# A gated cross-attention and FP4 feed-forward block: the first chunk's q stack in halves, three crossings into buffers of their own, the last tile's rounding on two engines

## The chip, the cores and the metric
One Trainium2 chip, of which one core is used. Time is device microseconds (us) of one execution. Engines are named TensorE (PE; its weight loads PEld), VectorE (DVE), ScalarE (ACT), GpSimd (POOL) and SyncE (SP, which here only issues DMAs).

## What is computed
x is 2 x 2048 tokens of width 512, the context 2 x 128 tokens of width 256; 16 heads of 32.

```
x = x + tanh(g_xattn) * attention(layernorm(x), ctx, ctx)     # Wq, Wk, Wv, Wo with biases
x = x + tanh(g_ffn) * ffn(layernorm(x))
def ffn(x):                      # inner width 1408
    return fp4_linear(silu(fp4_linear(x, w_gate)) * fp4_linear(x, w_up), w_down)
def fp4_linear(x, w):            # blocks of 16 along the last axis, for x and for w
    scale = max(|block|) / 6;  q = nearest of 0, .5, 1, 1.5, 2, 3, 4, 6 to |block| / scale
    return (sign * q * scale of x) @ (sign * q * scale of w).T
```

## The kernel before
All large matmuls are made of f16 halves: a value is split into a high and a low part (`xth`/`xtl`, `wqh`/`wql`, `qh`/`ql`) and a product is three matmuls. The tokens of the attention go in 8 chunks of 512 (`body(i)`, i = 0 to 7, in the program of each engine); the feed-forward block then goes in 32 tiles of 128 tokens. Each engine has its own hand-written order, and semaphores tie them together; nothing else orders the work.

**A chunk.** TensorE transposes the next chunk's normalised x (`transposes`, L648); ScalarE casts it (`x_high`, L912), VectorE takes the rest (`x_low`, L1135). TensorE makes the next q in 48 matmuls, 12 for each of four tiles mt (`q_product`, L670), in two banks; ScalarE writes each tile out as `qh` and `qf` (`q_out`, L952 and L954), GpSimd makes `ql` (`q_low`, L468). DMAs stack qh, ql, qh and two rows over each other in `qs` (98 rows for each head; `stack_rows`, L269), and the stacked q meets the stacked keys `ks` in 16 rounds of `max_scores` (L703), one for 128 tokens and 4 heads, between which q matmuls are put. VectorE takes each round's maxima (`maximum`, L1154) from four banks; `max_transposed` (L710) turns them, and they go into `qs` as two more rows. Then come `scores` (L766), ScalarE's exponentials (L1076) and `attend` (L780, L786), 4 heads at a time, each group waiting for VectorE's copy `o_raw` (L1169) of the group before.

**The first chunk.** Weights and x arrive, and powers of two for the scales are worked out on VectorE in small chained steps; they end in `fac_ok` (L1405). SP stacks k (L263) and, once all of q is there, q: eight DMAs for qh, while ScalarE issues four for ql. `normalised(1)` (L932) is ScalarE's, between the second and third `q_out(0, ...)`. ScalarE then issues the load of w_up (L1001, 2.8 MB), splits wo (`woh`, L1004 and L1006), prepares the bias bo (L1008 to L1012) and only then runs `q_out(1, 0)` and `q_out(1, 1)`. w_gate was loaded by one DMA (L922); `gate_maxima` (L1227) and `up_maxima` (L1232) take the block maxima of both. `wq_low` is L1383.

**The weights' units.** w_gate, w_up and w_down are quantised in 34 units of 128 x 512 (384 at a row's end), in chunks 1 to 6 (5, 6, 6, 6, 6, 5 units): load into one of six slots (`load_unit`, L290), scale on GpSimd (`unit_scaled`, L497), round with ScalarE and VectorE (L1221, L1223), scale back on GpSimd (`unit_back`, L502), split, and in the next chunk cross by a transposing DMA (`cross_unit`, L303). Units 22 and up are w_down's: they cross into their own slot, go to DRAM (`store_unit`, L309), and only then may the slot be loaded again. SP does it in `exchange(i)`, ahead of the chunk's q stack.

**A tile of the feed-forward block.** gate and up products (L1769), silu, a block quantisation of h in three parts c of 512, 512 and 384 columns: `hsn` on VectorE (L1967), `h_back` on GpSimd (L1727), the cast `h_high` on ScalarE (L1859), `h_low` on GpSimd (L1735), a transposing DMA for each part (L1690), `down` on TensorE (L1815), `result` on VectorE (L1973).

## Time and profile before
| | |
|---|---|
| median of 3 runs | 1059.99 us (1059.20 to 1061.01) |
| profiled execution, its own time | 1059.13 us |
| its span | 1057.3 us |
| TensorE busy | 1030.3 us, 97% of the span |
| VectorE, ScalarE, GpSimd busy | 87%, 43%, 51% |
| mean granted clock of TensorE | 0.995 of full speed |
| TensorE busy in the first three of 40 slices | 6, 8 and 9 tenths; 9 or more in all others |

The profile is of one execution. A row of a timeline is start, duration, engine, line, operation, destination<-sources and count, and in brackets how long the engine had stood idle before it and what released it. A 2.4 GHz clock is a granted clock of 1.00; 0.50 is 1.2 GHz.

### The profile page before, as it was taken

The numbers are of one execution on the slowest core, as the hardware profiler recorded it, in microseconds if no ns is written. First come the engines' busy times: TensorE is split into PE (matmuls) and PEld (weight loads), VectorE is DVE, ScalarE is ACT, GpSimd is POOL, SyncE is SP. The second block draws the span as 40 slices with busy tenths as digits, with TensorE's granted clock in tenths as the row PEclk, the third lists the DMA queues.
The fourth block names the chain that finished last, engine by engine and source line by source line (L and its number), as shares of the span: only waits on it lengthen the run. The fifth ranks groups of instructions, "written<-read, shape, count | busy, mean of one in ns | idle before, by whom it ended". The sixth has DMA issues, their size and how long they took to land.

```text
span 1057.3 us, 18548 instructions
## 1 busy us (share of the span) xinstructions
PE 1030.3 (97%) x6416; PEld 515.4 (49%) x6416; DVE 916.4 (87%) x1958; ACT 454.5 (43%) x754; POOL 537.2 (51%) x587
## 2 busy tenths in 40 slices
PE   6899999999999999999999999999999999999998
PEld 4445545545455544444444444444444444444443
...
GB/s 300 214 157 261 183 190 172 196 200 183 191 207 165 227 87 79 86 90 81 96 68 91 81 78 86 85 87 76 88 77 94 67 97 77 92 70 97 57 79 74
DMA packets 229404, 131.77 MB, mean 125 GB/s; under 512 B 179037, under 2 KB 196201, under 8 KB 229098
## 3 DMA queue, kind: packets, MB, share of 16 engines
...
q14 instruction: 21, 0.17, 0.1%
...
## 4 chain that ended last, share of the span: by engine, by line
PE 75%; DVE 10%; POOL 5%; issue 4%; ACT 3%; DMA 2%; ACTq 1%; SPq 0%; POOLq 0%; DVEq 0%
PE bank L1769 37%; PE bank L1815 19%; PE bank L670 5%; PE bank L752 5%; PE bank L780 2%; PE bank L703 2%; PE bank L786 2%; PE bank L766 2%; DVE nm L1154 1%; POOL ohl L472 1%; DMA xc<-in_x_dram 1%; ACT probs_out L1076 1%; POOL h L1727 1%; DVE st L1123 1%; PE bank L648 1%
## 5 line engine op out<-in xcount | busy, mean ns | idle before, releaser
L1769 PE MATMUL bank<-gate_up,qf 128*128 128x512 f16 (+1 forms) x2304 | 463.9, 361 | 0.0
L1769 PEld LDWEIGHTS bank<-gate_up,qf 128*128 128x128 f16 x2304 | 224.7, 98 | 231.2 <-issue 0.4
L1815 PE MATMUL bank<-down_w,h_across 128*128 128x512 f16 x1056 | 233.1, 379 | 2.2 <-DMA h_across<-h_parts 1.4
L1727 POOL TENSOR_TENSOR h<-h,hsn 128x512 f32<-128x512 f32 (+1 forms) x96 | 93.2, 985 | 139.8 <-DVE hsn L1967 139.8
L1815 PEld LDWEIGHTS bank<-down_w,h_across 128*128 128x128 f16 x1056 | 103.1, 98 | 124.0 <-DVE yr L1973 1.8
L1868 ACT ACTIVATE bank<-h 128x512 f32<-128x512 f32 (+1 forms) x96 | 54.3, 565 | 232.0 <-DVE h L1937 228.1
L1735 POOL TENSOR_TENSOR h_parts<-h,h_parts 128x512 f16<-128x512 f32 (+1 forms) x96 | 101.8, 1074 | 0.0
L1859 ACT CAST h_parts<-h 128x512 f16<-128x512 f32 (+1 forms) x96 | 55.9, 583 | 101.4 <-POOL h L1727 101.4
L1154 DVE TENSOR_REDUCE nm<-bank 128x4 f32<-128x512 f32 x128 | 82.6, 685 | 9.7 <-PE bank L703 9.4
L1550 POOL TENSOR_TENSOR xc<-xc,xs 128x512 f32<-128x512 f32 x32 | 33.9, 1058 | 109.9 <-DVE xc L1545 109.9
L1917 DVE TENSOR_TENSOR h<-sg,bank 128x512 f32<-128x512 f32 (+1 forms) x96 | 61.1, 636 | 26.8 <-ACT sg L1848 26.8
L752 PE MATMUL bank<-woh,ohl 128*128 128x512 f16 x256 | 82.5, 379 | 0.0
L1076 ACT ACTIVATE probs_out<-bank,small 128x512 f32<-128x512 f32 x128 | 76.8, 694 | 7.6 <-PE bank L766 7.5
L1848 ACT ACTIVATE sg<-bank,w_powers 128x512 f32<-128x512 f32 (+1 forms) x96 | 61.9, 645 | 41.8 <-PE bank L1769 41.7
L1503 POOL TENSOR_TENSOR f_lt<-f_lt,w_powers 128x1 f32<-128x1 f32 x32 | 17.3, 541 | 100.2 <-DVE f_lt L1497 100.2
L1937 DVE TENSOR_TENSOR h<-h,hrc 128x512 f32<-128x512 f32 (+1 forms) x96 | 64.0, 666 | 3.3
L1950 DVE SCALAR_TENSOR_TENSOR h<-bank,h 128x512 f32<-128x512 f32 (+1 forms) x96 | 62.1, 647 | 3.3
L1920 DVE TENSOR_REDUCE ham<-h 128x32 f32<-128x512 f32 (+1 forms) x96 | 61.6, 642 | 3.3
L1947 DVE SCALAR_TENSOR_TENSOR h<-bank,h 128x512 f32<-128x512 f32 (+1 forms) x96 | 61.3, 639 | 3.0 <-ACT bank L1868 3.0
L703 PE MATMUL bank<-ks,qs 98*128 98x128 f16 x512 | 49.9, 221 | 2.8 <-issue 2.2
L1566 POOL TENSOR_TENSOR xhl<-xc,xhl 128x512 f16<-128x512 f32 x32 | 37.0, 1157 | 25.7 <-ACT xhl L1559 25.7
L703 PEld LDWEIGHTS bank<-ks,qs 98*128 98x128 f16 x512 | 37.7, 98 | 25.3 <-issue 3.6
...
## 6 DMA issues: line engine op xcount, KB each, us to landing
...
```

Source lines behind the costliest of these rows:

```text
L703: m = mm(max_bank(i, n)[:, g * LKV:(g + 1) * LKV], qs[p][0:ROWS, h, t * P:(t + 1) * P], ks[0:ROWS, h, p, :], start=g == 0, stop=True, skip ...
L752: m = mm(bank[t % 2][:], a[:, kt, t * P:(t + 1) * P], w[:, kt, :], start=False, stop=n == 3 * KT - 1)
L1076: a.activation(pr[:, n % 8, :], bank[2 + n % 4][:], ACT.Exp, scale=cexp).then_inc(s["exp_ok"], 1)
L1154: d.tensor_reduce(nm[:, t, hg * G:(hg + 1) * G], max_bank(i, n)[:].rearrange("p (g k) -> p g k", g=G), AX.X, ALU.max, negate=True).then_in ...
L1727: g.tensor_tensor(blocks(hb[p][:, a:b]), blocks(hb[p][:, a:b]), per_block(hsn[:, a // BLK:b // BLK], WIDE[c] // BLK), ALU.mult).then_inc(s ...
L1735: g.tensor_tensor(low, hb[p][:, a:b], high, ALU.subtract).then_inc(s["hl_ok"], 1)
L1769: m = nc.tensor.matmul(bank[banks_of(i, c)[half]][:, 0:WIDE[c]], xt[:, a, :], w[:, kt, col:col + WIDE[c]], start=k == 0, stop=k == 3 * KT - 1)
L1815: m = mm(out_bank(i)[:], across(ft, h, i), w[:, ft, :], start=ft == 0 and n == 0, stop=ft == FT - 1 and n == 2)
L1848: nc.scalar.activation(sg[c % 2][:, 0:WIDE[c]], bank[banks_of(i, c)[0]][:, 0:WIDE[c]], ACT.Silu, scale=cgu).then_inc(s["sg_ok"], 1)
L1920: d.tensor_reduce(ham[:, a // BLK:b // BLK], blocks(hb[p][:, a:b]), AX.X, ALU.max, apply_absolute_value=True).then_inc(s["hred"], 1)
L1937: d.tensor_tensor(blocks(hb[p][:, a:b]), blocks(hb[p][:, a:b]), per_block(hrc[:, ba:bb], bb - ba), ALU.mult).then_inc(s["ha_ok"], 1)
L1950: d.scalar_tensor_tensor(hb[p][:, a:b], hm[:, 0:WIDE[c]], GRID_MIN, hb[p][:, a:b], ALU.max, ALU.subtract).then_inc(s["hq_ok"], 1)
```

## The change
The first chunk's q goes into the stack in two halves of heads: heads 0 to 7 need only tiles 0 and 1 of q and have a semaphore of their own, `qs_half`; SP issues all of that half (the ql rows too), the other half is shared between SP and ScalarE. The first chunk's 16 rounds of `max_scores` run heads first, so that the first eight need the first half only, and eight q matmuls stand ahead of them instead of 16. The load of w_up, and SP's load of the third x chunk, come behind the stack. w_gate comes in two DMAs. `normalise(1)` and `gate_maxima(0, 5)` stand on VectorE ahead of `x_low(1)`; `norm_stats(1)` on GpSimd behind two `q_low`; `v_product(0)` on TensorE ahead of `transposes(1)`. Units 22, 26 and 27 cross into two buffers made from `w_maxima`, widened, so their slots are loaded again at once. `bo_sel` and `zero` move within `aux`. In the last two chunks `residual(i, 0)` stands behind a transposition. In the last tile VectorE does `h_back` of part 0 and `h_low` of part 1.

```diff
@@ -90,7 +90,10 @@
-        am = sb("w_maxima", [P, 2 * FT * XB + KT * FB], f32, ph)
+        PAD = 1024 - 2 * FT * XB
+        am_all = sb("w_maxima", [P, PAD + 2 * FT * XB + KT * FB], f32, ph)
+        am = am_all[:, PAD:]
+        down_across = [am_all[:, 512 * n:512 * n + 512].bitcast(f16) for n in range(2)]
...
@@ -190,6 +194,9 @@
+        def stacked(i):
+            return STACK * (i // 2 + 1) - (16 if i % 2 == 0 else 0)
...
@@ -214,6 +221,7 @@
+        scratch = {2 * FT: 0, units[5][3].u: 0, units[5][4].u: 1}
@@ -231,6 +239,9 @@
+        def token_and_heads(i, n):
+            return divmod(n, HG) if i >= 1 else (n % TC, n // TC)
...
@@ -289,14 +300,22 @@
+                def landed(w):
+
+                    if w.u in scratch:
+                        return down_across[scratch[w.u]][:, 0:2 * w.width]
+                    return raw[w.slot][:].bitcast(f16)[:, 0:2 * w.width]
...
                     sp.wait_ge(s["w_lo"], w.u + 1)
+                    if w.u == units[5][3].u:
+                        sp.wait_ge(w_st[units[4][-1].slot], 16 * stores(units[4][-1]))
...
                     if w.down:
-                        dst = raw[w.slot][:].bitcast(f16)[:, 0:2 * w.width].rearrange("p (b n) -> p b n", n=P)
+                        dst = landed(w).rearrange("p (b n) -> p b n", n=P)
...
@@ -317,11 +336,11 @@
                             cross_unit(out_[n])
-                            if not out_[n].down and n < len(in_):
+                            if (not out_[n].down or out_[n].u in scratch) and n < len(in_):
                                 load_unit(in_[n])
                         if 1 <= n <= len(out_) and out_[n - 1].down:
                             store_unit(out_[n - 1])
-                        if 2 <= n < len(out_) + 2 and n - 2 < len(in_) and out_[n - 2].down:
+                        if 2 <= n and n - 2 < len(in_) and out_[n - 2].down and out_[n - 2].u not in scratch:
                             sp.wait_ge(w_st[n - 2], 16 * stores(out_[n - 2]))
                             load_unit(in_[n - 2])
...
@@ -340,6 +359,8 @@
                     if i + 2 <= last:
                         sp.wait_ge(s["xt_ps"], KT * (i + 2))
+                        if i == 0:
+                            sp.wait_ge(qs_dma[0], stacked(0))
                         sp.dma_start(xc[:], xchunk(x_rows, row_of(i + 2))).then_inc(x_in, 16)
...
@@ -371,11 +392,13 @@
-                    residual(i, 0)
+                    if i < last - 1:
+                        residual(i, 0)
                     if i >= 1:
                         store(i - 1, 3)
                     if i >= last - 1:
                         tiles.transposed(sp, 0, i - last + 1, i - last + 1)
+                        residual(i, 0)
                     residual(i, 1)
...
@@ -384,10 +407,22 @@
                 stack_k(2, kl)
-                stack_zero(0)
+                stack_zero(0, qs_half)
+                def stack_half(a, r, src):
+
+                    for g in range(G):
+                        h = g + G * 2 * a
+                        sp.dma_start(qs[0][DK * r:DK * r + DK, h:h + G + 1:G, :],
+                                     src[DK * g:DK * g + DK, 2 * a:2 * a + 2, :]).then_inc((qs_half, qs_dma[0])[a], 16)
+
+                sp.wait_ge(s["qh_ok"], 2)
+                stack_half(0, 0, qh)
+                sp.wait_ge(s["ql_ok"], 2)
+                stack_half(0, 1, ql)
+                stack_half(0, 2, qh)
                 sp.wait_ge(s["qh_ok"], KT)
-                stack_rows(0, 0, qh)
-                stack_rows(0, 2, qh)
+                stack_half(1, 0, qh)
+                stack_half(1, 2, qh)
...
@@ -579,9 +614,9 @@
-                norm_stats(1)
                 q_low(0, 0)
                 q_low(0, 1)
+                norm_stats(1)
                 q_low(0, 2)
                 q_low(0, 3)
...
@@ -689,7 +724,9 @@
-                    t, hg = divmod(n, HG)
+                    t, hg = token_and_heads(i, n)
+                    if i == 0 and n == 8:
+                        pe.wait_ge(qs_dma[0], stacked(0))
...
@@ -800,19 +837,23 @@
                 def body(i):
                     if i < last:
+                        if i == 0:
+                            v_product(0)
                         transposes(i + 1)
                         if i == 0:
-                            v_product(0)
                             maxima_across(3, bank[7], mx[:, 5:8])
                             pe.wait_ge(s["qf_ok"], KT)
-                            q_product(1, 0, 4)
+                            q_product(1, 0, 6)
                             maxima_everywhere(3, bank[7], 3)
-                            q_product(1, 4, 16)
+                            q_product(1, 6, 8)
                         else:
                             q_product(i + 1, 0, 16)
                         if i == 0:
                             pe.wait_ge(s["ks_dma"], 16 * 3 * G)
-                    pe.wait_ge(qs_dma[i % 2], STACK * (i // 2 + 1))
+                    if i >= 1:
+                        pe.wait_ge(qs_dma[i % 2], stacked(i))
+                    else:
+                        pe.wait_ge(qs_half, STACK)
...
@@ -821,10 +862,8 @@
                         max_scores(i, n)
                         if i < last:
-                            if i >= 1:
-                                q_product(i + 1, 16 + n * 2, 18 + n * 2)
-                            else:
-                                q_product(1, 16 + 3 * n // 2, 16 + 3 * (n + 1) // 2)
+                            first = 16 if i >= 1 else 8
+                            q_product(i + 1, first + n * 2, first + n * 2 + 2)
...
@@ -919,20 +958,17 @@
-                act.dma_start(gu_raw[:, 0, :, :], w_gate.rearrange("(t p) n -> p t n", p=P)).then_inc(ld_raw[0], 16)
+                for t0, t1, done in ((0, 5, ld_raw[0]), (5, FT, gate_late)):
+                    act.dma_start(gu_raw[:, 0, t0:t1, :], w_gate.rearrange("(t p) n -> p t n", p=P)[:, t0:t1, :]
+                                  ).then_inc(done, 16)
...
@@ -997,11 +1033,15 @@
                             act.wait_ge(s["ql_ok"], KT)
                             for g in range(G):
-                                act.dma_start(qs[0][DK:2 * DK, g:H:G, :], ql[DK * g:DK * g + DK, :, :]).then_inc(qs_dma[0], 16)
+                                h = g + 2 * G
+                                act.dma_start(qs[0][DK:2 * DK, h:h + G + 1:G, :], ql[DK * g:DK * g + DK, 2:KT, :]
+                                              ).then_inc(qs_dma[0], 16)
+                            act.wait_ge(s["fac_ok"], 4)
+                            a.activation(woh[:], wo_raw, ACT.Copy, scale=cwo).then_inc(s["wsplit_h"], 1)
+                            q_out(1, 0)
                             act.dma_start(gu_raw[:, 1, :, :], w_up.rearrange("(t p) n -> p t n", p=P)
                                           ).then_inc(ld_raw[1], 16)
-                            act.wait_ge(s["fac_ok"], 4)
-                            a.activation(woh[:], wo_raw, ACT.Copy, scale=cwo).then_inc(s["wsplit_h"], 1)
+                            v_scaled(0)
...
@@ -1010,10 +1050,8 @@
-                        q_out(i + 1, 0)
-                        if i == 0:
-                            v_scaled(0)
-                        else:
+                        if i >= 1:
+                            q_out(i + 1, 0)
                             rd_high(i - 1)
...
@@ -1087,8 +1125,6 @@
                 for mt in range(KT):
                     q_out(0, mt)
-                    if mt == 1:
-                        normalised(1)
...
@@ -1137,8 +1173,10 @@
                 def normalise(i):
                     dve.wait_ge(s["shift_ok"], i + 1)
+                    if i == 1:
+                        dve.wait_ge(s["xt_ps"], KT)
                     for t in range(TC):
-                        d.tensor_scalar(xc[:, t, :], xc[:, t, :], rstd[:, t:t + 1], shift[:, t:t + 1],
+                        d.tensor_scalar(xc[:, t, :], (x_next if i == 1 else xc)[:, t, :], rstd[:, t:t + 1], shift[:, t:t + 1],
                                         ALU.mult, ALU.add).then_inc(s["xn_ok"], 1)
...
@@ -1392,6 +1430,8 @@
                 d.tensor_reduce(mx[:, 5:6], wo_raw, AX.XY, ALU.max, apply_absolute_value=True).then_inc(s["mx_ok"], 1)
+                gate_maxima(0, 5)
+                normalise(1)
                 x_low(1)
...
@@ -1403,7 +1443,6 @@
                 d.tensor_scalar(cout, cout, tg, None, ALU.mult).then_inc(s["fac_ok"], 1)
-                gate_maxima(0, 5)
...
@@ -1686,7 +1725,10 @@
                 sp.wait_ge(s["hh_ok"], count(j, p, NC, c + 1))
-                sp.wait_ge(s["hl_ok"], count(j, p, NC, c + 1))
+                if i == last and c == 1:
+                    sp.wait_ge(s["hl_second"], 1)
+                else:
+                    sp.wait_ge(s["hl_ok"], count(j, p, NC, min(c + 1, 2) if i == last else c + 1))
...
@@ -1755,7 +1797,10 @@
-        h_parts(NT // 2 - 1, 1, last)
+        h_back(NT // 2 - 1, 1, 1)
+        h_low(NT // 2 - 1, 1, last, 0)
+        h_back(NT // 2 - 1, 1, 2)
+        h_low(NT // 2 - 1, 1, last, 2)
...
@@ -1966,6 +2014,17 @@
+        def back_first(j, p):
+            dve.wait_ge(s["hsn_ok"], count(j, p, 1, 1))
+            dve.wait_ge(s["hq_ok"], count(j, p, NC, 1))
+            d.tensor_tensor(blocks(hb[p][:, 0:512]), blocks(hb[p][:, 0:512]), per_block(hsn[:, 0:512 // BLK], 512 // BLK),
+                            ALU.mult).then_inc(s["ho_first"], 1)
+
+        def low_second(j, p):
+            high, low = parts(1)
+            dve.wait_ge(s["hh_ok"], count(j, p, NC, 2))
+            d.tensor_tensor(low, hb[p][:, 512:512 + WIDE[1]], high, ALU.subtract).then_inc(s["hl_second"], 1)
...
@@ -2007,10 +2066,13 @@
             row_scale(j, p, i)
+            if i == last:
+                back_first(j, p)
             h_rounded(j, p, 2)
...
         run_tiles(dve, body)
         result(NT // 2 - 2, 1, last - 2)
+        low_second(NT // 2 - 1, 1)
         result(NT // 2 - 1, 0, last - 1)
         result(NT // 2 - 1, 1, last)
```

VectorE in the first chunk, from wo's maximum (L1394 before, L1432 now) to the chunk's maxima. Before:

```order
L1394 TENSOR_REDUCE small<-qs 128x1
L1135 TENSOR_TENSOR xtl<-bank,xth 128x512 x4
L1190 TENSOR_REDUCE aux<-bank 3x1
L1191 TENSOR_SCALAR aux<-ident,aux 3x3
L1196 TENSOR_SCALAR small<-bank 128x3
```

```order
L1405 TENSOR_SCALAR small<-small,w_powers 128x1
L1227 TENSOR_REDUCE w_maxima<-gate_up 128x5x32
L1154 TENSOR_REDUCE nm<-bank 128x4 x16
L1276 SCALAR_TENSOR_TENSOR nl<-bank,nh 16x512
```

Now:

```order
L1432 TENSOR_REDUCE small<-qs 128x1
L1265 TENSOR_REDUCE w_maxima<-gate_up 128x5x32
L1179 TENSOR_SCALAR xc<-probs_out,small 128x512 x4
L1171 TENSOR_TENSOR xtl<-bank,xth 128x512 x4
L1228 TENSOR_REDUCE aux<-bank 3x1
L1229 TENSOR_SCALAR aux<-ident,aux 3x3
L1234 TENSOR_SCALAR small<-bank 128x3
```

```order
L1445 TENSOR_SCALAR small<-small,w_powers 128x1
L1192 TENSOR_REDUCE nm<-bank 128x4 x16
L1314 SCALAR_TENSOR_TENSOR nl<-bank,nh 16x512
```

The block maxima of w_gate moved from behind the factors (L1405) to ahead of x's low part, together with four normalising steps that ScalarE had.

ScalarE in the first chunk, from the casts of the second chunk's x to the end of `q_out(1, 1)`. Before:

```order
L912 CAST xth<-bank 128x512 x4
L1000 DMA qs<-ql 32x4x512 x4
L1001 DMA gate_up<-in_L_ffn_w_up_dram 128x11x512
L1004 ACTIVATE woh<-qs,small 128x2048
L1006 ACTIVATE qs<-qs,small 128x2048
L1008 ACTIVATE w_unit<-w_unit,small 128x512
L1010 ACTIVATE w_unit<-w_unit,small 128x512
L1012 CAST w_unit<-w_unit 128x512
L952 ACTIVATE qh<-bank,small 128x512
L954 ACTIVATE qf<-bank,small 128x512
L959 ACTIVATE v<-bank,small 128x512
L952 ACTIVATE qh<-bank,small 128x512
L954 ACTIVATE qf<-bank,small 128x512
```

Now:

```order
L951 CAST xth<-bank 128x512 x4
L1037 DMA qs<-ql 32x2x512 x4
L1040 ACTIVATE woh<-qs,small 128x2048
L988 ACTIVATE qh<-bank,small 128x512
L990 ACTIVATE qf<-bank,small 128x512
L1042 DMA gate_up<-in_L_ffn_w_up_dram 128x11x512
L995 ACTIVATE v<-bank,small 128x512
L1046 ACTIVATE qs<-qs,small 128x2048
L1048 ACTIVATE w_unit<-w_unit,small 128x512
L1050 ACTIVATE w_unit<-w_unit,small 128x512
L1052 CAST w_unit<-w_unit 128x512
L988 ACTIVATE qh<-bank,small 128x512
L990 ACTIVATE qf<-bank,small 128x512
```

The load of w_up and `q_out(1, 0)` with v's copy changed places with the two long splits' halves: `q_out(1, 0)` now comes right behind `woh`, while `q_out(1, 1)` stays last.

SP in chunk 5, around unit 22 (`xhl` is its source). Before, then now:

```order
L290 DMA w_unit<-in_L_ffn_w_down_dram 128x384
L303 DMA_TRANSPOSE w_unit<-xhl 128x8x128
L309 DMA w_down_split<-w_unit 128x4x128 x2
L290 DMA w_unit<-in_L_ffn_w_down_dram 128x512
L269 DMA qs<-qh 32x4x512 x4
```

```order
L301 DMA w_unit<-in_L_ffn_w_down_dram 128x384
L322 DMA_TRANSPOSE w_maxima<-xhl 128x8x128
L301 DMA w_unit<-in_L_ffn_w_down_dram 128x512
L328 DMA w_down_split<-w_maxima 128x4x128 x2
L280 DMA qs<-qh 32x4x512 x4
```

The load of the sixth unit moved from behind the two stores to ahead of them. For units 26 and 27 in chunk 6 it is the same, and the other three units' loads keep their place behind their stores.

## Rows read from the trace of the kernel before
**Rows 1.** Who waited for whom, TensorE: us in total, times, longest.

```profile
PE bank L780 <- DVE probs_out L1169: 2.9, 4, 1.2
```

**Rows 2.** Timeline of TensorE, first chunk: start us, us, what.

```profile
46.41 0.38 PE L703 MATMUL bank<-ks,qs 98*128 98x128 f16 x4 [2.22 <-issue]
...
58.42 0.60 PE L710 MATMUL bank<-ident,nm 128*16 128x128 f32 x4 [0.88 <-DVE nm L1154]
```

**Rows 3.** Windows: busy us of each engine; PEclk is the granted clock.

```profile
46.00:48.00 2.00, 1.58 (x16) 1.09 (x17) 1.60 (x3) 1.97 (x2) 0.00 (x0) 0.97 0.90 308
48.00:50.00 2.00, 2.00 (x12) 1.31 (x11) 1.41 (x4) 1.94 (x4) 0.00 (x0) 0.50 0.95 331
50.00:52.00 2.00, 1.59 (x10) 0.72 (x9) 1.37 (x2) 2.00 (x4) 0.24 (x1) 0.68 1.04 400
```

**Rows 4.** Timeline of VectorE, first chunk.

```profile
37.97 2.48 DVE L1135 TENSOR_TENSOR xtl<-bank,xth 128x512 f16<-128x512 f32 x4 [4.61 <-ACT xth L912]
...
43.49 0.21 DVE L1405 TENSOR_SCALAR small<-small,w_powers 128x1 f32<-128x1 f32 x1
43.62 2.81 DVE L1227 TENSOR_REDUCE w_maxima<-gate_up 128x160 f32<-128x2560 f32 x1
```

**Rows 5.** All of line L1383: ns min/median/max, first and last start.

```profile
L1383 DVE SCALAR_TENSOR_TENSOR wql<-qs,small,wqh x2: 1247/1919/2591, 21.2 to 28.8; 128x1024 f16<-128x1024 f32 x2
```

**Rows 6.** Timeline of SP and ScalarE, first chunk.

```profile
36.83 6.00 SPq L269 DMA_DIRECT2D qs<-qh  x8
...
44.19 2.00 ACT L1004 ACTIVATE woh<-qs,small 128x2048 f16<-128x2048 f32 x1 [4.80 <-DVE small L1405]
...
52.71 0.79 ACT L954 ACTIVATE qf<-bank,small 128x512 f32<-128x512 f32 x1
```

**Rows 7.** DMA issues (KB, us to landing), and VectorE's timeline.

```profile
gate_up<-in_L_ffn_w_gate_dram ACTq DMA_DIRECT2D x1, 2816.0 KB, 17.6
gate_up<-in_L_ffn_w_up_dram ACTq DMA_DIRECT2D x1, 2816.0 KB, 15.3
...
66.18 1.73 DVE L1232 TENSOR_REDUCE w_maxima<-gate_up 128x96 f32<-128x1536 f32 x1
```

**Rows 8.** Timelines of SP, GpSimd, VectorE and TensorE, chunks 4 and 5.

```profile
261.33 1.33 SPq L303 DMA_TRANSPOSE w_unit<-xhl  x1
...
267.91 0.35 SPq L290 DMA_DIRECT2D w_unit<-in_L_ffn_w_down_dram  x1
...
271.05 1.06 POOL L497 TENSOR_TENSOR w_unit<-w_unit,w_recip 128x512 f32<-128x512 f32 x1 [3.99 <-DMA w_unit<-in_L_ffn_w_down_dram]
...
274.07 6.07 POOL L502 TENSOR_TENSOR w_unit<-w_unit,w_negscale 128x512 f32<-128x512 f32 x6
...
236.57 1.91 DVE L1141 TENSOR_SCALAR xc<-xc,small 128x512 f32<-128x512 f32 x4
...
277.26 3.62 DVE L1141 TENSOR_SCALAR xc<-xc,small 128x512 f32<-128x512 f32 x4
...
281.53 1.06 PE L780 MATMUL bank<-probs_out,v 128*32 128x512 f32 x8 [1.24 <-DVE probs_out L1169]
```

**Rows 9.** Chunk 6: timelines, and all of line L1526 (ns).

```profile
311.58 0.84 POOL L497 TENSOR_TENSOR w_unit<-w_unit,w_recip 128x384 f32<-128x384 f32 x1 [2.12 <-DMA w_unit<-in_L_ffn_w_down_dram]
...
L1526 DVE TENSOR_SCALAR xs<-xs x32: 168/1196/1201, 314.7 to 1006.2; 128x32 f32<-128x32 f32 x32
...
317.11 1.07 PE L780 MATMUL bank<-probs_out,v 128*32 128x512 f32 x8 [0.38 <-DVE probs_out L1169]
```

**Rows 10.** Timelines of SP and TensorE, the last tile.

```profile
1043.54 4.47 SPq L1690 DMA_TRANSPOSE h_across<-h_parts  x3
...
1046.75 7.28 PE L1815 MATMUL bank<-down_w,h_across 128*128 128x512 f16 x33 [1.38 <-DMA h_across<-h_parts]
```

**Rows 11.** Timelines of GpSimd and VectorE where the block begins.

```profile
369.14 2.27 POOL L472 TENSOR_TENSOR ohl<-probs_out,ohl 128x512 f16<-128x512 f32 x2 [1.91 <-ACT ohl L969]
...
370.37 1.59 DVE L1937 TENSOR_TENSOR h<-h,hrc 128x512 f32<-128x512 f32 x1
```

More of the change, by code:

```diff
@@ L183, in gated_block @@
         qs_dma = [sem(f"qs_dma{p}") for p in range(2)]
+        qs_half, gate_late = sem("qs_half"), sem("gate_late")
         x1_out = [sem(f"x1_out{n}") for n in range(2)]
@@ L270, in stack_rows, with stack_zero @@
                                      src[DK * g:DK * g + DK, :, :]).then_inc(qs_dma[i % 2], 16)
-                def stack_zero(i):
+                def stack_zero(i, done=None):
                     sp.dma_start(qs[i % 2][3 * DK:3 * DK + 2, :, :], zero.rearrange("r (o c) -> r o c", o=1)
-                                 .to_broadcast([2, H, CH])).then_inc(qs_dma[i % 2], 16)
+                                 .to_broadcast([2, H, CH])).then_inc(done or qs_dma[i % 2], 16)
                 def residual(i, n):
@@ L306, in store_unit @@
                     sp.wait_ge(w_tr[w.part], 16 * crossings(w))
-                    hl = raw[w.slot][:].bitcast(f16)[:, 0:2 * w.width].rearrange("p (h k n) -> p h k n", h=2, n=P)
+                    hl = landed(w).rearrange("p (h k n) -> p h k n", h=2, n=P)
                     for h in range(2):
@@ L519, in body @@
                         rd_parts(i - 1)
-                    pool.wait_ge(qs_dma[i % 2], STACK * (i // 2 + 1))
+                    pool.wait_ge(qs_dma[i % 2], stacked(i))
                     q_low(i + 1, 0)
@@ L950, in q_out @@
                     if i >= 1 and mt == 0:
-                        act.wait_ge(qs_dma[(i - 1) % 2], STACK * ((i - 1) // 2 + 1))
+                        act.wait_ge(qs_dma[(i - 1) % 2], stacked(i - 1))
                     a.activation(qh[:, mt, :], bank[mt % 2][:], ACT.Identity, bias=bqs[:, mt:mt + 1],
@@ L1854, in h_high @@
         def h_high(j, p, i, c):
-            act.wait_ge(s["ho_ok"], count(j, p, NC, c + 1))
+            if i == last and c == 0:
+                act.wait_ge(s["ho_first"], 1)
+            else:
+                act.wait_ge(s["ho_ok"], count(j, p, NC, c if i == last else c + 1))
             if i >= 1:
```

24 lines of the change are left out of this document (10 added, 14 removed).

## The prediction
> **What bounds the kernel.** I read the busy shares first: TensorE is busy 97% of the span of 1057.3 us, so only its idle time and its slow clock can be won, some 27 us of idle, of which the first 5.6 wait for the first loads. Then TensorE's own waits in order of size: the largest after the loads are four waits of `attend` for VectorE's copy `o_raw` (L1169), 2.9 us [rows 1]. The timeline of TensorE in the first 60 us gives the third [rows 2]: the row that starts at 46.41 follows 2.22 us of idleness. The page calls that "issue", but what `max_scores` waits for there is the q stack: `qs_dma[0]`. The windows show what follows it: the granted clock is 0.97, 0.50 and 0.68 in three stretches of 2 us, and since it is either full or half (the 1.2 GHz level), half speed held for 2 x (0.03 + 0.50 + 0.32) / 0.5 = 3.4 us [rows 3]. That wait cost about 1.7 us more. Last, the end: 1.38 us before the last tile's `down` [rows 10]. From the fourth slice on the page has TensorE at nine tenths or more everywhere, and behind the chunks the change touches only the last tile. A microsecond won before is a microsecond of time.
>
> **The first chunk.** The half stack removes the visible wait. Its 12 issues start when `qh_ok` is 2, about 29.5; an issue took SP 0.65 to 0.75 us (8 in 6.00) [rows 6], so the last leaves at about 38, and half the heads are there when TensorE comes. The question is what is late next. I followed VectorE [rows 4]. Before, it stood still 4.61 us ahead of `x_low(1)` at 37.97, so wo's maximum had ended at 33.36.
> - `q_low(0, 0)` now goes ahead of `norm_stats(1)` on GpSimd, at 28.55, just before VectorE's second `wq_low` (28.79). L1383 took 1.25 us with GpSimd idle and 2.59 at 21.2, where GpSimd was in its subtraction for `kl` [rows 5]. So that one now ends at 30.9, 0.9 later, and wo's maximum at 34.2; TensorE's third product waits about 0.5 for it.
> - `gate_maxima(0, 5)`, 2.75 us, comes next: 37.0. The whole load had landed at 33.5, so no wait for it.
> - `normalise(1)`, moved from ScalarE. The same four rows took 1.91 us with GpSimd idle and 3.62 with it busy [rows 8]. GpSimd is in its 16 short `spread_weights` steps of 0.26 us there, between the two; I take 2.5: 39.5.
> - The first four transposes and the first `x_high` take 0.8 more: `x_low(1)` starts at 40.3, 2.3 later than before. TensorE fills part of that with `v_product(0)`, moved ahead, and idles about 2 us from 37.4.
> - From `x_low(1)` to `fac_ok` (end of L1405, 43.70) it was 5.73 us: 46.05 now, where VectorE used to come out of `gate_maxima` at 46.4. So VectorE starts its 16 maxima at the same time as before (46.1 against 46.84), and TensorE its first `max_scores` at about 44.3 instead of 46.41, with 8 q products done instead of 16.
>
> ScalarE decides next [rows 6]. From `woh` (44.19) to the end of `q_out(1, 1)` (53.50) are 9.3 us; the order changes but not the set, the issue of the load for up being hidden behind `qf`. It starts with `fac_ok`, so it ends at 46.1 + 9.3 = 55.4. TensorE needs that bank for product 36, after `max_scores` 14; paced by VectorE (ten maxima in 6.07, 0.61 each) against its own 0.65 per round it arrives at about 53.5 and waits 1.9. Then a round of 0.65 and the 16th maximum, 0.7: `max_transposed` at 56.85 against 58.42 [rows 2]. The second half of the stack: ScalarE's four issues end at 44.5 to 45.9; before, the last ended at 42.84 and the matmul came 3.6 us later, so it is there at 48.1 to 49.5, for a need at about 49.4. I book nothing. **Gain 1.5 us.** Bounds: `normalise` at 1.9 gives 2.1; at 3.6 it gives 0.4, and if the clock falls after the wait of 1.9 another 1.7 goes, 3.4 us at half speed, for TensorE alone carries the next 4.7 us: -1.3. I take the upper part, since the wait that was followed by a fall here was longer, 2.22.
>
> **The down units.** SP's place first: chunk 5 loads its sixth unit only after unit 22 was stored, issue at 267.91; GpSimd waited 3.99 us for it, so its six `unit_back` ran from 274.07 to 280.1, over VectorE's `normalise(5)` at 277.26, which took 3.62 instead of 1.91. `o_raw` came 1.7 late and TensorE waited 1.24 [rows 8]. Now the load follows the crossing (261.33 + 1.33), at 262.7, lands by 267, and GpSimd, having done five by 267.06, goes straight on. Its `unit_back` would end at 275.2, but the last waits for VectorE's rounding at 275.0: 276.2, a microsecond before `normalise(5)`. The 1.24 go. ScalarE's wait of 0.72 for the same unit goes too, and with it two waits of 0.19 in `scores`. **Gain 1.6**, bounds 0.4 (half the overlap stays) and 1.6. In chunk 6 the last unit waited 2.12 us for its load, and GpSimd's four late `unit_back` held VectorE's two small `xs` steps of `scales` up (the second, L1526, took 1.20 at most and 0.17 at least) [rows 9]. Both together are 1.7 us of VectorE ahead of a wait of 0.38 and three of 0.19. **Gain 0.9**, bounds 0 and 0.95. What is queued behind SP's new wait for a store (unit 26) is a q stack, and the store is tens of us old: nothing. The later order of `residual` and `transposed` on SP costs nothing: x_out comes over 10 us later.
>
> **The last tile.** `h_back` of part 0 (1.04 on GpSimd) goes to VectorE (0.69, as L1937), beside part 1 on GpSimd. Both are released by `hsn` at 1040.19. Side by side: VectorE done 1040.93, cast 1041.60, `h_low(0)` to 1042.8, transposition issued 0.69 us earlier than 1043.54 [rows 10]. But do they run side by side? The trace says no [rows 11]: L1937, with both inputs in SBUF, took 1.59 us at 370.37 while GpSimd was in its `ohl` pair until 371.41. So one waits for the other. If VectorE is first (it waits only for itself, with 0.04 us between such steps, GpSimd came 0.07 after), part 1 ends at 1041.9, `h_low(0)` at 1043.05: **gain 0.45**. If GpSimd is first, part 0 is done at 1041.95 and the issue comes at 1043.85: loss 0.3. Bounds -0.3 and 0.7.
> The Trainium skill, page "SBUF — State Buffer", section on reading the diagram, says the same as a rule: a VectorE instruction with two SBUF inputs and a GpSimd one that reads SBUF exclude each other for the whole instruction. By that rule the 0.69 of side by side is not to be had. By what rows 11 show, the trace agrees.
>
> **Sum.** 1.5 + 1.6 + 0.9 + 0.45 = 4.4 us. The profiled execution took 1059.13, 0.86 below the median of the runs: 1054.7 on its scale, 1055.6 on the median's. About 0.2% (2.1 us) is what a measurement of this kernel can tell from no change.
>
> **Rivals.**
> 1. The head gives nothing: the wait for `q_out(1, 1)` brings the clock down, or `normalise(1)` runs into `q_low` at 3.6 us. For: a fall follows a wait of 2.2 here. Against: the new wait is at 1.9. The sum is 2.9: 1057.0.
> 2. The down units do nothing, because some `unit_back` still meets `normalise(5)`. 4.4 - 2.5 = 1.9: 1058.1.
> 3. GpSimd takes the lock first in the last tile. 4.4 - 0.75: 1056.3. [...]
> 4. Slower: the load for up. It is issued at about 49.1 to 50.4 instead of 42.84, and VectorE wants it in `up_maxima(0, 3)`, at 66.18 before and 64.7 now [rows 7]. It took 15.3 us: 64.4 to 65.7. At the 17.6 us of gate's it lands at 68.0, VectorE stands 3.3 us with `o_raw(0, 0)` behind it, `attend` waits as long, and a fall of the clock adds 1.7: 4.4 turns into -0.6, 1060.6. It decides from a landing after 64.7. Against: most of the 15.3 us were shared with the q stack and the x chunk, which are now ahead; I expect 10 us.
> 5. The change does not do what it says: the first `max_scores` starts no earlier than 46.4, since x's transposition is the bound and not the stack. That is rival 1 in another place, at the same price; I count it there.
>
> **Chances.** Forecast 0.45, first rival 0.25, second 0.08, third 0.15, fourth 0.07. The range goes from 1053.3 (all upper bounds, 5.35 us, give 1054.6, and the scatter of the runs 1.3 more) to 1059.2, which takes in the first three rivals and most mixtures; the fourth and worse sums of the head lie outside. Faster by over 0.2% means below 1057.9: nearly all of the forecast, most of rivals 1 and 3, little of 2: 0.75. Within 0.2%: 0.20. Slower: 0.05, the fourth with more than 17.6 us.
>
> **What would show it.** In the changed profile: the first `max_scores` near 44.3 with no wait for the stack; `fac_ok` near 46; TensorE's wait at product 36 with `qf` as its releaser; `max_transposed` near 56.9; no half clock after it; the load for up landing before 62; in chunk 5 `normalise` at 1.9 us and no wait in `attend`; GpSimd without its waits of 3.99 and 2.12; the first part of the last tile issued for transposition 2.9 us after `hsn` instead of 3.35. Wrong it would be if `max_transposed` is not before 58.4, or if the copies of chunk 5 are still late.

## The result, and the profile after

| | before | changed |
|---|---|---|
| median of the runs | 1059.91 us (4 runs, 1059.20 to 1061.01) | 1054.15 us (4 runs, 1052.87 to 1055.11) |
| profiled execution, its own time | 1059.13 us | 1055.11 us |
| its span | 1057.3 us | 1053.3 us |
| TensorE busy | 1030.3 us | 1028.3 us |
| mean granted clock | 0.995 | 0.998 |

The ratio is 0.9942, interval 0.9928 to 0.9957: 5.8 us faster, where 4.4 were forecast. The two profiled executions differ by 4.0 only, since the first is 0.8 below its median and the second 1.0 above. One profile of each is thus not enough to divide the gain; with the experiments there are fourteen.

The first chunk of the changed kernel, timelines of VectorE, TensorE, ScalarE and SP:

```profile
27.47 1.25 DVE L1421 SCALAR_TENSOR_TENSOR wql<-qs,small,wqh 128x1024 f16<-128x1024 f32 x1
31.96 2.80 DVE L1265 TENSOR_REDUCE w_maxima<-gate_up 128x160 f32<-128x2560 f32 x1
34.69 2.54 DVE L1179 TENSOR_SCALAR xc<-probs_out,small 128x512 f32<-128x512 f32 x4
38.27 2.48 DVE L1171 TENSOR_TENSOR xtl<-bank,xth 128x512 f16<-128x512 f32 x4 [1.04 <-ACT xth L951]
...
43.28 0.22 DVE L1445 TENSOR_SCALAR small<-small,w_powers 128x1 f32<-128x1 f32 x1
43.41 0.68 DVE L1192 TENSOR_REDUCE nm<-bank 128x4 f32<-128x512 f32 x1
...
42.00 0.39 PE L740 MATMUL bank<-ks,qs 98*128 98x128 f16 x4
52.76 0.39 PE L705 MATMUL bank<-xth,wqh 128*128 128x512 f16 x1 [1.14 <-ACT qf L990]
54.37 0.60 PE L747 MATMUL bank<-ident,nm 128*16 128x128 f32 x4 [0.35 <-DVE nm L1192]
...
43.53 2.00 ACT L1040 ACTIVATE woh<-qs,small 128x2048 f16<-128x2048 f32 x1 [3.83 <-DVE small L1445]
43.67 0.38 ACTq L1042 DMA_DIRECT2D gate_up<-in_L_ffn_w_up_dram  x1
...
28.40 2.54 SPq L415 DMA_DIRECT2D qs<-qh  x4
30.98 2.88 SPq L415 DMA_DIRECT2D qs<-ql  x4
33.91 7.64 SPq L415 DMA_DIRECT2D qs<-qh  x12
43.45 0.38 SPq L364 DMA_DIRECT2D xc<-in_x_dram  x1
```

They answer to [rows 2, 4, 6]. VectorE stood still 4.61 us ahead of `x_low(1)`; the gate maxima and `normalise(1)` now fill that, and 1.04 us of idleness is left. The first `max_scores` comes at 42.00 with no wait for the stack, and `max_transposed` at 54.37 instead of 58.42. Of these 4.05 us not all belong to the change. VectorE's second `wq_low`, ahead of which the change moves nothing of VectorE's, starts at 27.47 here and at 28.79 before. Measured from it, `max_transposed` is at 26.90 against 29.63: 2.7 us.

Chunk 5, timelines of GpSimd and VectorE:

```profile
259.72 5.70 POOL L532 TENSOR_TENSOR w_unit<-w_unit,w_recip 128x512 f32<-128x512 f32 x6
267.38 4.69 POOL L537 TENSOR_TENSOR w_unit<-w_unit,w_negscale 128x512 f32<-128x512 f32 x5
272.45 1.06 POOL L537 TENSOR_TENSOR w_unit<-w_unit,w_negscale 128x512 f32<-128x512 f32 x1 [0.38 <-DVE w_unit L1261]
...
273.80 1.91 DVE L1179 TENSOR_SCALAR xc<-xc,small 128x512 f32<-128x512 f32 x4
```

Against [rows 8]: GpSimd does its six units without the wait of 3.99, is done at 273.51, and `normalise(5)` takes 1.91 instead of 3.62. TensorE has no wait in `attend`. Chunk 6 is less clean, timelines of SP, ScalarE and TensorE:

```profile
281.92 0.38 SPq L292 DMA_DIRECT2D xr<-in_x_dram  x1
282.35 0.94 SPq L1513 DMA_DIRECT2D xc<-x_after_attention  x2
283.33 1.70 SPq L322 DMA_TRANSPOSE w_unit<-w_parts  x1
...
289.60 0.62 ACT L1024 CAST w_parts<-w_unit 128x512 f16<-128x512 f32 x1 [4.54 <-DMA w_unit<-w_parts]
...
298.19 0.39 PE L789 MATMUL bank<-woh,ohl 128*128 128x512 f16 x1 [0.48 <-POOL ohl L507]
299.30 0.39 PE L789 MATMUL bank<-woh,ohl 128*128 128x512 f16 x1 [0.29 <-POOL ohl L507]
...
324.22 1.02 PE L1814 MATMUL bank<-gate_up,qf 128*128 128x512 f16 x4 [0.74 <-DMA qf<-xhl]
```

The wait in `attend` [rows 9] has gone, but three new ones have come. The first two go back through GpSimd and ScalarE to the first transposition of a down unit, issued right behind three loads. And the last tile, timelines of VectorE, GpSimd, SP and TensorE:

```profile
1036.06 0.27 DVE L2015 TENSOR_SCALAR hsn<-hs,hrow 128x88 f32<-128x88 f32 x1
1036.36 0.69 DVE L2020 TENSOR_TENSOR h<-h,hsn 128x512 f32<-128x512 f32 x1
...
1036.40 1.56 POOL L1769 TENSOR_TENSOR h<-h,hsn 128x512 f32<-128x512 f32 x1 [11.36 <-DVE hsn L2015]
...
1039.24 4.03 SPq L1732 DMA_TRANSPOSE h_across<-h_parts  x3
...
1042.68 0.59 PE L1860 MATMUL bank<-down_w,h_across 128*128 128x512 f16 x2 [1.19 <-DMA h_across<-h_parts]
```

VectorE is first by 0.04 us and takes its 0.69; GpSimd's step takes 1.56 instead of 1.04, so it stood outside for the half microsecond. The Trainium skill, page "SBUF — State Buffer", section "SBUF: two separate sides", says that such a pair excludes each other for the whole instruction; by that rule the trace agrees. The transposition is issued 2.91 us after `hsn` (1036.33), 3.35 before.

### The profile page after: what moved, and what is told of

Same layout as the page of the kernel before. It is cut to its first block, busy times and chain, and to the rows that moved or that the text cites. A ratio compares the mean times of both kernels' runs of the same rounds, so it can differ in the third digit from the quotient of the medians.

```text
span 1053.3 us, 18564 instructions
## 1 busy us (share of the span) xinstructions
PE 1028.3 (98%) x6416; PEld 513.6 (49%) x6416; DVE 913.3 (87%) x1964; ACT 450.9 (43%) x750; POOL 536.6 (51%) x585
## 4 chain that ended last, share of the span: by engine, by line
PE 75%; DVE 10%; issue 4%; POOL 3%; DMA 3%; ACT 3%; SPq 2%; ACTq 0%; POOLq 0%; DVEq 0%
PE bank L1814 38%; PE bank L1860 19%; PE bank L789 5%; PE bank L705 4%; PE bank L817 2%; PE bank L823 2%; PE bank L803 2%; PE bank L740 1%; SPq L280 1%; DVE nm L1192 1%; POOL h_parts L1777 1%; POOL h L1769 1%; DMA w_unit<-w_parts 1%; DVE xtl L1171 1%; DMA w_unit<-xhl 1%
## 5 line engine op out<-in xcount | busy, mean ns | idle before, releaser
L1542 POOL TENSOR_TENSOR f_lt<-f_lt,w_powers 128x1 f32<-128x1 f32 x32 | 17.3, 541 | 100.2 <-DVE f_lt L1536 100.2
```

## The experiments

Twelve runs were made beside the kernel before and the changed one, each of 5 to 12 executions. Every time below is a median. Columns: ratio to the kernel before with its interval (in the twelve runs against 12 to 26 executions of it, medians 1059.60 to 1059.95); from VectorE's second `wq_low` to the first `max_scores` and to `max_transposed` of chunk 0; the time from `max_transposed` of chunk 5 to that of chunk 7.

| run | us | ratio (interval) | max_scores | max_transposed | chunks 5+6 |
|---|---|---|---|---|---|
| before | 1059.91 | | 17.62 | 29.63 | 83.48 |
| changed | 1054.15 | 0.9942 (0.9928, 0.9957) | 14.53 | 26.90 | 82.26 |
| again | 1054.33 | 0.9946 (0.9933, 0.9959) | 14.74 | 27.10 | 82.27 |
| head_only | 1057.78 | 0.9985 (0.9977, 0.9994) | 14.74 | 27.11 | 83.96 |
| down_only | 1056.17 | 0.9964 (0.9951, 0.9977) | 17.62 | 30.94 | 80.06 |
| tail_only | 1058.69 | 0.9988 (0.9979, 0.9997) | 17.66 | 29.70 | 83.78 |
| gm_only | 1059.83 | 0.9998 (0.9988, 1.0007) | 17.68 | 29.53 | 83.46 |
| gm_late | 1055.92 | 0.9963 (0.9950, 0.9976) | 14.97 | 29.93 | 79.76 |
| whole | 1055.19 | 0.9958 (0.9944, 0.9973) | 16.46 | 27.51 | 80.50 |
| whole_loads | 1055.80 | 0.9968 (0.9952, 0.9984) | 16.54 | 27.59 | 79.55 |
| up_early | 1054.26 | 0.9955 (0.9941, 0.9969) | 15.04 | 27.42 | 79.84 |
| load_late | 1055.40 | 0.9959 (0.9944, 0.9973) | 14.88 | 27.24 | 80.98 |
| collide | 1055.07 | 0.9951 (0.9938, 0.9964) | 14.89 | 27.25 | 80.51 |
| x_late | 1053.92 | 0.9935 (0.9922, 0.9949) | 15.57 | 27.94 | 80.30 |

**The parts alone.** Each is the kernel before with only those hunks of the diff; `again` is the changed kernel.

> The changed kernel once more. The first profile started 1.1 us ahead of the profile of before (the end of TensorE's third product, 32.70 against 33.83) and got to max_transposed 4.05 us earlier. Theory A (that start is the execution's, not the change's): the head is ahead by about 3.0 when the start is not, and the third product ends anywhere from 32.7 to 34. Theory B (the change itself starts the kernel earlier): the third product ends near 32.7 again, max_transposed near 54.4. The late second third of chunk 4 (1.3 us given back behind a transposition that landed 2 us later) returns if it belongs to the change, and is gone if it was chance. The wait of 0.74 before the first gate and up products of tile 0 returns in any case. Time 1054 by both.

> Only the part in the first chunk (halves of the q stack, up's load behind, normalise(1) and gate_maxima moved, gate in two pieces). Theory A: 3.0 us faster than before, 1057.0, max_transposed near 55.4. Theory B: 4.0 faster, 1056.0. Rival (the prediction's own size of this part, 1.5): 1058.5.

> Only the down units in buffers of their own, with SP's later residual in the last two chunks. Theory A: between max_transposed of chunks 5 and 6 TensorE wins 2.0 (41.9 becomes 39.9), and loses part of it in chunk 6, 0.8, to the wait for tile 0's transposition: 1.2 faster, 1058.8. Theory B (the prediction): both chunks win, 2.5 faster, 1057.5. Rival: nothing, 1060.0.

> Only the last tile's share between VectorE and GpSimd. VectorE first at the lock, as in the profile of the changed kernel: the transposition is issued 0.44 earlier, of which 0.2 reached TensorE there (wait 1.19 instead of 1.38): 1059.8. Theory B (all 0.45 arrives): 1059.5. Rival (GpSimd first): 1060.3, issue 3.65 after hsn. These lie within the scatter of the runs; the profile's issue time decides.

Theory A held for the start: in `again` the second `wq_low` came at 28.96, and over all fourteen profiles it lies at 27.49 to 28.79 with the old head and at 26.96 to 29.07 with the new one. The late stretch in chunk 4 was chance too: from `max_transposed` to `max_transposed` it took 40.3 in `again` and in before, 41.6 in changed. The wait of 0.74 did not return, against the expectation; its cause stays open. The head alone gives 1.6 us by the ratio (0.6 to 2.4) and 2.5 by its profile, between its rival (1.5) and theory A (3.0). The down units alone give 3.8 (2.4 to 5.2), more than any theory had: both chunks win, 1.7 to 2.1 us in chunk 5 (41.60 to 41.95 in four profiles with the old exchange, 39.87 to 39.89 in nine of the ten with the new one, 40.50 in `again`) and up to 2.2 in chunk 6. The tail alone measured 1.3 (0.3 to 2.2), but its profile shows 0.2: TensorE waited 1.22 (1.19 in changed, 1.15 in `again`), against 1.38 to 1.41 in the four profiles with the old tail. What more the median had cannot be placed. The three ratios add up to 6.7 us, where the whole change has 6.1 by its ratio and 5.7 in `again`; the intervals are wide enough for that.

**What the head's gain hangs on.** One edit in VectorE's order on each kernel, and the stack in two steps:

```
gm_only, on before:                        gm_late, on changed:
+ gate_maxima(0, 5)                        - gate_maxima(0, 5)
  x_low(1)                                   normalise(1)
  ...                                        ...
- gate_maxima(0, 5)   (after fac_ok)       + gate_maxima(0, 5)   (after fac_ok)

whole, on changed:
      pe.wait_ge(qs_half, STACK)
+     pe.wait_ge(qs_dma[0], stacked(0))    (ahead of max_scores 0, not 8)

up_early, on changed: the load of w_up ahead of wait_ge(fac_ok, 4)
whole_loads = whole + up_early, and
- if i == 0: sp.wait_ge(qs_dma[0], stacked(0))   (ahead of the x chunk)
```

> The changed kernel, with gate_maxima(0, 5) (2.8 us of VectorE) behind the factors, where it was before. Theory A (it now lies in time in which VectorE would wait for TensorE's v_product and transposes): x_low(1) only 0.4 earlier, VectorE's maxima start 2.3 later, max_transposed 2 later, 1056.2. Rival (it is on the path to fac_ok, which ScalarE's woh to q_out(1,1) waits for): fac_ok 2.5 earlier, the wait at product 36 gone, max_transposed 1 earlier, 1053.2.

> The kernel before, with nothing changed but gate_maxima(0, 5) moved ahead of x_low(1), into VectorE's wait of 4.6 us. Theory A (it pays only if the first max_scores comes early too: the stack holds that at 46.4): first max_scores and max_transposed as before from VectorE's second wq_low (17.6 and 29.6 us after it), 1059.9. Rival (the move alone carries the head's gain): max_transposed 27.0 to 27.5 us after wq_low, 1057.3.

> The changed kernel, with TensorE waiting for both halves of the q stack ahead of its first max_scores. The second half has landed when SP issues the x chunk (43.45). Theory A (after the halves ScalarE's q_out(1,1) bounds, so most of what the halves give is in its shadow): first max_scores at 43.6 instead of 42.0, VectorE's maxima 0.8 later, TensorE's wait of 1.14 at product 36 gone, max_transposed 0.5 later, 1054.7; 1.7 more if the clock falls to half there. Rival (the halves carry the head's gain): max_transposed 2 or more later, 1056.3 and above, at the full clock.

> The changed kernel, with the load for up issued before woh again, right behind ScalarE's part of the q stack (near 41.9 instead of 43.7). Theory A (it was nowhere near the path: up_maxima wants it at 62, it landed at 57.8): no change, 1054.2, landing near 57. Rival (ahead of the second half of the stack and of the x chunk it takes their bandwidth): the second half lands over 2 us later, product or max_scores 8 waits for it, 1055.5.

> The changed kernel without everything that its head does for the stack except the order of SP's issues: TensorE waits for both halves, the load for up is issued ahead of woh and the x chunk without waiting for the stack. Theory A (the stack is early because SP's issues start at 28 instead of 37; which loads follow it matters little): first max_scores 14.5 to 17 us after VectorE's second wq_low (16.5 in the run with both halves awaited), max_transposed 27.5 to 28, 1054.9. Rival (the loads behind it are what brings the stack home): first max_scores 18 or more after it, max_transposed 29 or more, 1056.5.

VectorE and TensorE in gm_late, TensorE in gm_only, TensorE in whole:

```profile
43.93 2.81 DVE L1265 TENSOR_REDUCE w_maxima<-gate_up 128x160 f32<-128x2560 f32 x1
47.40 0.40 PE L740 MATMUL bank<-ks,qs 98*128 98x128 f16 x4 [2.08 <-DVE nm L1192]
57.48 0.61 PE L747 MATMUL bank<-ident,nm 128*16 128x128 f32 x4 [0.35 <-DVE nm L1192]
```

```profile
45.91 0.38 PE L703 MATMUL bank<-ks,qs 98*128 98x128 f16 x4 [2.28 <-issue]
```

```profile
43.42 0.38 PE L738 MATMUL bank<-ks,qs 98*128 98x128 f16 x4 [1.35 <-DMA qs<-ql]
```

Theory A named the right side in all five, though not every size: in gm_late `max_transposed` came 3.0 us later and not 2, since `x_low(1)` started no earlier (11.10 after `wq_low`, 10.80 in changed), and whole and whole_loads took 0.5 and 0.9 more than forecast. With the gate maxima late, an early `max_scores` only turns the wait for the stack into one of 2.08 for VectorE, and `max_transposed` is where it was before the change (29.93). With them early and the stack late, nothing moves either (gm_only). **The gain needs both,** the gate maxima early and the rest of the new head; gm_late kept all of that rest, so its pieces are parted only by the next three runs. Waiting for the whole stack costs 1.4 to 1.9 us at the first `max_scores` but 0.1 to 0.6 at `max_transposed` (the lower ends against up_early, in which `wq_low` was held up as it was in whole), for ScalarE's `q_out(1, 1)` bounds next: TensorE's wait of 1.14 at product 36 is gone in whole. And the loads behind the stack do almost nothing: with both at their old places the stack is home 16.5 us after `wq_low`, against 17.6. What is left in whole_loads is that SP begins to issue at 28 instead of 37, and that ScalarE's four pieces are half as large. The last issue itself does not end earlier (14.6 us after `wq_low`, 14.0 before); but TensorE goes on 1.9 us after it instead of 3.6, which fits a stack of which two thirds were issued long before. That the early start is the cause is thus argued and not shown by a run of its own. whole_loads was timed at 1055.8, within its interval of whole and up_early.

**Chunk 6.** Two edits of SP's order around the transposition that came late, and one of the same kind in the chunks before:

```
load_late, in exchange(6):   cross unit 0, cross unit 1, then
+ tiles.load(sp, 0, 0), tiles.load(sp, 0, 1)     (- ahead of exchange)

collide, ahead of tiles.load(sp, 0, 0):
+ sp.wait_ge(s["w_lo"], units[last - 2][0].u + 1)

x_late, in exchange(1) to exchange(5): cross unit 0, cross unit 1, then
+ sp.dma_start(xc, x chunk i + 2)                (- ahead of exchange)
```

> The changed kernel, with SP's two loads of chunk 6 for tiles 0 and 1 behind the first two transpositions of down units instead of ahead of them. In the two profiles of the changed kernel the first of these transpositions was issued while those loads ran, took 6.2 and 6.8 us (3.6 where it was issued 2.5 us after them, before the change and with the head alone), ScalarE waited 4.5 and 5.4 us for it, GpSimd's ohl came late and TensorE waited 0.8 and 1.0 in out_product, 0.6 more in one for q_out. Theory A (the loads slow the transposition, the change has moved it onto them): it takes 3.6 or less, these waits go, and max_transposed of chunk 7 comes 0.8 to 2.2 earlier: 1052.9. Rival (the late transposition has another cause): waits as before the edit, 1054.2.

> The changed kernel, with SP's two loads for tiles 0 and 1 in chunk 6 held until GpSimd has rounded the first down unit, so that the first transposition is always issued right behind them. Theory A (the loads slow the transposition, and whether they meet is chance, set by when the residual of chunk 5 could be loaded): ScalarE waits 3.3 to 5.4 us for the transposition in its fourth cast, as where they met by chance, and chunks 5 and 6 (max_transposed of 5 to that of 7) take 80.5 to 82.3 together, not 79.8 to 80.1. Rival (the late residual itself is what makes that stretch long, not the meeting): a residual load near +23 us and chunks of 79.8 to 80.1 in spite of the meeting.

> The changed kernel, with SP's load of the x chunk in chunks 1 to 5 behind the second transposition of weight units instead of ahead of the first. In chunk 4 that load leads the first transposition by 2.5 us; it landed in 3.8 us in some profiles (chunk of 40.3 us from max_transposed to max_transposed) and in 5.6 in others (41.0 to 41.8). Theory A (the load slows it where they overlap): 3.7 or less each time, chunk 4 at 40.3 or less, and chunks 1 to 3 no longer: 1053.2. Rival (the loss only moves to a later transfer, as in the run with late tile loads): 1054.2. Second rival (x comes too late for VectorE's statistics, wanted some 10 us later): above 1055.

Profiles with SP's order of the changed kernel already had this experiment by chance. SP loads the residual of chunk 5, then the two tiles, then issues the transposition. up_early, where the loads were early (SP and ScalarE):

```profile
282.40 0.38 SPq L292 DMA_DIRECT2D xr<-in_x_dram  x1
282.82 0.94 SPq L1513 DMA_DIRECT2D xc<-x_after_attention  x2
284.77 1.29 SPq L322 DMA_TRANSPOSE w_unit<-w_parts  x1
...
288.77 0.62 ACT L1024 CAST w_parts<-w_unit 128x512 f16<-128x512 f32 x1 [2.14 <-DMA w_unit<-w_parts]
```

Here the transposition follows 1.0 us after the last tile load and ScalarE waits 2.14. Counted from `max_transposed` of chunk 5, the residual's load was issued at 22.7 to 23.6 in down_only, gm_late, up_early and whole_loads: wait 1.6 to 2.1, chunks 5 and 6 in 79.6 to 80.1. It was issued at 24.4 to 24.9 in changed, again, whole and x_late: wait 3.2 to 5.4, and 80.3 to 82.3. collide, which makes the meeting certain, gave 3.44 and 80.51: the expectation held, at its mild end, but its own residual came at 24.0, so that it does not part the tile loads from the residual's. load_late had a wait of 1.47 and no wait for `ohl`, yet 80.98: its second pair of stores was issued later, the fourth down unit with it, and GpSimd waited 2.65 us for that load. The collision was moved, not removed. x_late refutes my reading of chunk 4: with nothing issued in the 2.5 us ahead of it, the first transposition still took 4.87 us from its issue to the cast that waits for it (ScalarE waited 3.00), between the 3.8 and 5.9 that it took behind the x chunk. But x_late shows what a load directly ahead does. Its x chunk now stands right ahead of a later transposition, here the third of chunk 4 (SP and ScalarE):

```profile
208.74 0.43 SPq L343 DMA_DIRECT2D xc<-in_x_dram  x1
209.22 1.29 SPq L322 DMA_TRANSPOSE gate_up<-xhl  x1
...
216.99 0.62 ACT L1026 CAST xhl<-w_unit 128x512 f16<-128x512 f32 x1 [1.62 <-DMA gate_up<-xhl]
```

That is 7.8 us from issue to cast. By the landing in the trace it took 7.7 us, and 3.6 to 5.0 in the thirteen other profiles; in chunks 2 to 5 of x_late the transposition behind the x chunk landed in 7.0 to 8.3 us, and in 3.7 to 5.3 in changed. So a load right ahead slows a transposition, with no residual near; that chunk 6 is the same case is likely, and not shown. At 1053.92 it stands within its interval of the changed kernel; no version beat the changed one for certain.

## Why the forecast was right, and where it was not

- **The head: 1.5 forecast, 2.7 found** (2.4 to 2.8 against the three old heads at 29.53 to 29.70). The wait at product 36, its releaser and the order of the bounds (VectorE, then ScalarE) were as written; gate maxima 2.80 and `normalise(1)` 2.54 were within 0.05 of their terms. The maxima began 15.95 us after `wq_low`, where my steps have 17.3, and two steps of the prediction account for most of that, 0.7 us up to `x_low(1)` (10.8 for 11.5) and 0.5 from there. The first is GpSimd's `q_low` holding the second `wq_low` up by 0.9. In changed, VectorE was in time and GpSimd was the one stretched (two steps in 3.39 us, where one alone takes 1.16). Three of ten profiles with the new order went the other way (2.22, 2.13 and 1.96 us in up_early, whole and whole_loads). There `woh` began 16.3 to 16.6 us after `wq_low`, elsewhere 16.1 to 16.5 (17.1 in x_late, where the clock fell at 38.8). Most of the loss comes back in `normalise(1)`: its four rows took 2.1 us in those three and 2.5 to 2.8 in six others (3.6 in gm_late), where one row beside a `q_low` took 1.2 to 1.4 us instead of 0.54. So a certain loss was booked for an uncertain one, and even when lost it cost 0.2 to 0.5 (27.42 in up_early against 26.90 to 27.25). The second step is "from `x_low(1)` to `fac_ok` it was 5.73": it was 5.2 to 5.4 in nine of the ten profiles with the new order (6.0 in x_late). VectorE's small steps there are slower while GpSimd is in its `spread` steps, and in the new order these end before most of them. VectorE and GpSimd, before and then changed:

```profile
41.98 0.36 DVE L1399 TENSOR_TENSOR small<-small 128x1 f32<-128x1 f32 x1
38.65 4.22 POOL L449 TENSOR_SCALAR_AFFINE_SELECT spread<-spread 128x128 f16<-128x128 f16 x16
```

```profile
42.11 0.16 DVE L1439 TENSOR_TENSOR small<-small 128x1 f32<-128x1 f32 x1
35.53 4.98 POOL L484 TENSOR_SCALAR_AFFINE_SELECT spread<-spread 128x128 f16<-128x128 f16 x16
```

  By my steps the factors ended 17.3 after `wq_low` and the first `max_scores` came at 15.5; measured 16.0 and 14.5. My sum for `max_transposed` also has a slip: 55.4 + 0.65 + 0.7 is 56.75.
- **"That wait cost about 1.7 us more"** for the half clock [rows 3] was wrong in size. The clock fell in all four old heads, so none shows what the old head takes without it. VectorE waits for `max_scores` there three times, 1.5 us in all. One such wait in before, and VectorE in whole, where TensorE does not wait between the rounds:

```profile
49.99 0.69 DVE L1154 TENSOR_REDUCE nm<-bank 128x4 f32<-128x512 f32 x1 [0.59 <-PE bank L703]
```

```profile
43.84 10.57 DVE L1191 TENSOR_REDUCE nm<-bank 128x4 f32<-128x512 f32 x16 [0.44 <-PE bank L738]
```

  From the first maximum to `max_transposed` it is 11.58 us in before, 10.96 in changed (no fall, but the wait of 1.14), 10.63 in whole (neither) and 10.82 in gm_late (a fall behind the wait of 2.08). By this the fall was worth about 0.2 in gm_late and at most 1.0 in before, where TensorE also waited 0.41 for ScalarE. The 12.89 of down_only are mostly a wait of 1.92 for ScalarE at full clock, ahead of the fall. The sum had no term for it, but held it all the same: of its 1.57 us for the head (58.42 less 56.85) only 0.74 are an earlier start of the maxima, and 0.83 a shorter way from there, 10.75 for 11.58. Found were 2.1 and 0.6.
- **The down units: 2.5 forecast, 3.1 found** (83.7 on average against 80.6 in the seven profiles without an edit there). The cause was right in each step named: load behind the crossing, `normalise` at 1.91, no wait in `attend`, `unit_back` done before. The term was mis-sized: the waits of 0.19 in `scores`. TensorE in chunk 6, before and then in up_early:

```profile
319.15 0.39 PE L766 MATMUL bank<-qs,ks 98*128 98x512 f16 x1
319.73 0.39 PE L766 MATMUL bank<-qs,ks 98*128 98x512 f16 x1 [0.19 <-ACT probs_out L1076]
320.31 0.39 PE L766 MATMUL bank<-qs,ks 98*128 98x512 f16 x1 [0.19 <-ACT probs_out L1076]
320.88 0.39 PE L766 MATMUL bank<-qs,ks 98*128 98x512 f16 x1 [0.19 <-ACT probs_out L1076]
321.20 1.06 PE L780 MATMUL bank<-probs_out,v 128*32 128x512 f32 x8
```

```profile
315.38 1.04 PE L803 MATMUL bank<-qs,ks 98*128 98x512 f16 x4
316.35 1.07 PE L817 MATMUL bank<-probs_out,v 128*32 128x512 f32 x8
```

  Four with three waits take 2.05 us up to the next `attend`, four without take 0.97: each wait costs 0.36, not 0.19. With the wait of 0.38 that is 1.5 us where I read 0.95, and the term was capped there. In chunk 5 the same price makes 1.24 and two waits 2.0 us instead of 1.6, and 1.7 to 2.1 were found. The best profiles win 2.2 in chunk 6; what they have beyond 1.5 is open. Against it, chunk 6 takes up to 2.7 us longer where the late transposition stands in the way (42.38 in changed, 39.67 in whole_loads), which no step had.
- **The tail: 0.45 forecast, 0.2 found.** The lock went as forecast and the issue came 2.91 after `hsn`, where 2.9 stood; but the first matmul followed 3.44 us after the issue instead of 3.21. The step that failed is the one that took an earlier issue for an earlier landing.
- **Rival 4 was nowhere near.** The load for up left at 43.67, not after 49: ScalarE's queue sent it while `woh` was computing. It landed at 57.7. up_early shows that its place is worth nothing.
- **The sum.** 2.7 + 3.1 + 0.2 = 6.0 by the profiles, 5.8 by the runs. That is beyond the sum of my upper bounds (5.35), since the head's bound had the lock's 0.9 and the 5.73 in it and chunk 6's the waits at 0.19; only the 1.3 added for scatter kept it in the range. Rivals 1 to 3 did not come true.

## What to carry over

A wait is removed only if what stands behind it is early as well: here the stack and VectorE's gate maxima each hid the other; moving the gate maxima alone gained nothing, and neither did the rest of the head without them. Price a short wait by the distance between the starts of its neighbours and not by the idle time in brackets. And compare two profiles from a mark behind the start-up, after seeing how far that mark moves in runs of the same kernel.

## What the runs showed of the chip

The half clock comes at the same places but not in every execution. Windows of `again`, the columns as in [rows 3]:

```profile
62.00:64.00 2.00, 1.24 (x4) 0.30 (x3) 2.00 (x2) 2.00 (x4) 1.79 (x3) 0.88 0.97 205
64.00:66.00 2.00, 2.00 (x10) 0.50 (x13) 1.55 (x1) 2.00 (x5) 2.00 (x4) 0.50 0.96 198
66.00:68.00 2.00, 2.00 (x38) 1.16 (x31) 1.21 (x2) 0.50 (x1) 1.74 (x6) 0.76 0.59 117
```

That is 3.4 us at 1.2 GHz, in the stretch where `scores` waits for ScalarE (0.39 and twice 0.19). It happened there in nine of fourteen profiles, and not in before and changed. The step from `max_transposed` of chunk 0 to that of chunk 1 takes 37.6 us without it, 38.8 to 39.3 with 3.4 us at half speed, 40.2 and 40.5 with 6.8. It is the largest part of the scatter between executions that I could place. It came in two of the four profiles with the old head and in seven of the ten with the new one, too few to say whether the change bears on it. Two other things were unexpected: the first transposition of chunk 4 took from 3.8 to 5.9 us with the same issues around it, for which I have no cause; and when GpSimd's `q_low` began 0.02 us ahead of VectorE's `wq_low`, in changed it was GpSimd that was stretched (2.28 us), in up_early VectorE (2.22).
